# Token shift by the columns that transpositions write: an eight-core, three-part transformer block

**Trace summary.** One profiled execution on the slowest core, in us unless ns is written; L12 is line 12 of the kernel. 1 busy time (PEld: TensorE's weight loads), 2 busy tenths in 40 slices (PEclk: granted clock), 3 DMA queues, 4 the chain that ended last, 5 costly groups with the idle time before them and its releaser, 6 DMA issues.

```text
span 1136.9 us, 17101 instructions; the slowest of 8 cores (1131.5 to 1136.9 us)
## 1 busy us (share of the span) xinstructions
PE 889.6 (78%) x6022; PEld 746.1 (66%) x6022; DVE 652.2 (57%) x1832; ACT 516.6 (45%) x938; POOL 468.2 (41%) x533
## 2 busy tenths in 40 slices
PE   2368897999898995847788997993678877678896
PEld 1257786878787885837455555553557876666885
DVE  3656765656768662556787786014677434657432
ACT  2334454544565562313445666651345533334542
POOL 2775754646557630354211100026566124665121
PEclk9768999999999997977689998997789978888997
DMA  6400002000110003001000004000111010100000
GB/s 146 116 14 9 19 7 58 8 13 9 36 47 12 2 6 91 4 2 47 1 0 1 1 1 102 1 15 10 32 40 45 19 47 17 30 17 29 5 12 19
DMA packets 51236, 30.96 MB, mean 27 GB/s; under 512 B 30681, under 2 KB 46544, under 8 KB 51152
## 3 DMA queue, kind: packets, MB, share of 16 engines
q1 hardware_dynamic: 51152, 29.87, 10.2%
HBM read 25.73 MB, written 0.66 MB: 23 GB/s over the span
## 4 chain that ended last, share of the span: by engine, by line
PE 53%; DVE 17%; POOL 9%; issue 7%; ACT 7%; DMA 4%; SPq 2%; POOLq 0%; DVEq 0%; ACTq 0%
PE ffn_work_ps L714 9%; PE ffn_work_ps L715 8%; PE ffn_work_ps L716 8%; PE ffn_work_ps L722 5%; PE attn_st_ps L1648 4%; PE attn_o_ps L1683 3%; PE ffn_o_ps L782 3%; PE attn_s_ps L1665 3%; PE ffn_o_ps L780 3%; POOL ffn_inv L1236 2%; POOL ffn_qk_twice L1241 2%; PE ffn_st_ps L765 2%; POOL ffn_room L1228 2%; DMA ffn_staged<-in_L_ffn_wqkv 2%; DMA ffn_x_shift<-x_tile 2%
## 5 line engine op out<-in xcount | busy, mean ns | idle before, releaser
L1228 POOL TENSOR_TENSOR ffn_room<-ffn_room 128x512 f32<-128x512 f32 x53 | 68.2, 1288 | 137.4 <-DVE ffn_room L1094 137.4
L1265 POOL TENSOR_TENSOR ffn_actT_lo<-ffn_act,ffn_actT_hi 128x256 fp32r<-128x256 f32 (+1 forms) x84 | 57.5, 692 | 136.7 <-ACT ffn_actT_hi L1007 136.4
L714 PE MATMUL ffn_work_ps<-ffn_hnT_hi,ffn_w_hi 128*128 128x256 f32 (+1 forms) x336 | 99.0, 295 | 15.2 <-issue 4.9
L722 PE MATMUL ffn_work_ps<-ident,ffn_qk_twice 128*128 128x128 f32 x424 | 71.9, 334 | 44.3 <-POOL ffn_qk_twice L1241 24.3
L1241 POOL TENSOR_TENSOR ffn_qk_twice<-ffn_room,ffn_inv 128x1024 f32<-128x1024 f32 x53 | 102.9, 1962 | 2.1
L958 ACT ACTIVATE ffn_probs<-ffn_st_ps 128x512 f32<-128x512 f32 (+1 forms) x108 | 59.5, 558 | 89.5 <-PE ffn_st_ps L768 87.3
L2000 DVE CUSTOM_DVE_ANT_0 attn_s_ps<-attn_s_ps,attn_rough_mask 128x512 f32<-128x512 f32 (+3 forms) x160 | 91.1, 627 | 14.4 <-PE attn_s_ps L1665 14.3
L716 PE MATMUL ffn_work_ps<-ffn_hnT_hi,ffn_w_lo 128*128 128x256 f32 (+1 forms) x336 | 96.5, 288 | 0.0
L715 PE MATMUL ffn_work_ps<-ffn_hnT_lo,ffn_w_hi 128*128 128x256 f32 (+1 forms) x336 | 96.2, 287 | 0.0
L722 PEld LDWEIGHTS ffn_work_ps<-ident,ffn_qk_twice 128*128 128x128 f32 x424 | 61.9, 175 | 50.5 <-POOL ffn_qk_twice L1241 29.7
L1648 PE MATMUL attn_st_ps<-attn_qT,attn_kT 128*128 128x256 f32 x288 | 78.7, 357 | 5.3 <-ACT attn_probs L1835 5.0
(11 more groups left out here) (206 smaller groups left out, 2672.2 us busy)
## 6 DMA issues: line engine op xcount, KB each, us to landing
ffn_staged<-in_L_ffn_wqkv SPq DMA_DIRECT2D x16, 384.0 KB, 5.3
ffn_staged<-in_L_ffn_w SPq DMA_DIRECT2D x16, 341.0 KB, 3.3
ffn_rot<-in_rope_local SPq DMA_DIRECT2D x27, 128.0 KB, 3.6
ffn_x_shift<-x_tile SPq DMA_DIRECT2D x53, 63.5 KB
ffn_staged<-in_L_ffn_wo SPq DMA_DIRECT2D x8, 256.0 KB, 4.4
ffn_staged<-in_L_ffn_w SPq DMA_DIRECT2D x4, 384.0 KB, 3.9
x_tile<-in_L_attn_x SPq DMA_DIRECT2D x8, 128.0 KB, 4.0
ffn_staged<-in_L_ffn_w SPq DMA_DIRECT2D x4, 256.0 KB, 3.6
```

Source lines behind the costliest of these rows:

```text
L714: eng.matmul(out, ahi, bhi, start=(k == 0), stop=False)
L722: last = eng.transpose(bank[0:src.shape[1], m * P:(m + 1) * P], src, c["ident"][:, :])
L1228: eng.tensor_tensor(by_cos[:, g, :], by_cos[:, g, :], by_sin[:, g, :], ALU.add).then_inc(rope_sem, 1)
```

**Timings so far.**

- time, median of 3 runs: 1138.27 us (1138.04 to 1138.28)
- profiled execution: its own time, and the span of its slowest core: 1138.68 us, 1136.9 us
- busy in the span: PE, PEld, DVE, ACT, POOL: 889.6, 746.1, 652.2, 516.6, 468.2 us
- share of PE, DVE, POOL, issue, ACT, DMA in the chain that ended last: 53%, 17%, 9%, 7%, 7%, 4%
- mean granted TensorE clock of the cores: 0.887 to 0.893 of full speed
- DMA of `x_shift` in the chain that ended last: 2% of the span

**Reference program.**

```python
def shift_token(t):                      # the second half of the features comes from the token before
    t1, t2 = jnp.split(t, 2, axis=-1)
    t2 = jnp.pad(t2, ((0, 0), (1, 0), (0, 0)))[:, :-1]
    return jnp.concatenate([t1, t2], axis=-1)

def _layer(x, wqkv, qs, ksc, wo, lg, lb, w1, b1, w2, b2):
    h = shift_token(x)                   # the shift that is changed
    q, k, v = jnp.split(h @ wqkv, 3, axis=-1)
    ...                                  # heads, l2norm, rotary, window of 128 tokens
    x = x + local_attention(q, k, v) @ wo
    h = shift_token(x)                   # this one stays as it is
    h = (h - mu) / jnp.sqrt(var + 1e-05) * lg + lb
    a, g = jnp.split(h @ w1 + b1, 2, axis=-1)
    return x + (a * gelu(g)) @ w2 + b2

x = x + 0.5 * ffn(layernorm(x))          # phase ffn1, both layers
x = x + attn(layernorm(x))               # phase attn
x = x + 0.5 * ffn(layernorm(x))          # phase ffn2, both layers
```

**Patch.** For the shift ahead of the projections (stage H), no DMA is made any more. TensorE transposes three blocks into one PSUM bank in place of two: the second features of the tile before to columns 1 to 128, then the first features of the tile to columns 0 to 127 (over all but the last of those), then the second features of the tile to columns 129 to 256. Stage H waits for the additions that wrote `x_tile` and not for a copy. At the edge of a sequence a GpSimd multiplication by `edge_keep` goes to a new tile `x_kept` of 128 partitions. The shift ahead of the feed-forward (D2 to E1) keeps its DMAs. All three schedules have other offsets and turns, and SET stands earlier in ffn1.

```diff
             def wait_for_x(engine, n):
-                arrived = x_moved[slot(n)]
-                engine.wait_ge(arrived, base(arrived) + shifts(n) * (layer_of(n) + 1))
+                if layer_of(n):
+                    was = place[number[layer_of(n) - 1, tile_of(n)]]
+                    engine.wait_ge(work.freed(("z", *was)), work.turn(("z", *was)))
+                elif second:
+                    engine.wait_ge(*after.x_ready[tile_of(n) // 2])
+                else:
+                    engine.wait_ge(normalised.semaphore, normalised.value(n))
...
-                    if stage == "XN":
-
-                        if second:
-                            sp.wait_ge(*after.x_ready[tile_of(n) // 2])
-                        else:
-                            sp.wait_ge(normalised.semaphore, normalised.value(n))
-                        shift_x(n, x_moved)
                     if stage == "F2":
...
-                            elif not last_layer(tile):
-
-                                sp.wait_ge(work.freed(("z", n, t)), work.turn(("z", n, t)))
-                                shift_x(tile, x_moved)
...
-                        transposes((stage, n), [x_tok[:, slot(n), 0:P], x_shift[:, slot(n), :]])
+                        before = x_kept[:, :] if is_edge(n) else c["band"][:, P:2 * P] if tile_of(n) == 0 \
+                            else x_tile[:, tile_of(n) - 1, P:D]
+                        bank = work.fill(eng, (stage, n))
+                        for at, src in ((1, before), (0, x_tok[:, slot(n), 0:P]), (P + 1, x_tok[:, slot(n), P:D])):
+                            last = eng.transpose(bank[:, at:at + P], src, c["ident"][:, :])
+                        last.then_inc(work_ready, 1)
...
                         if stage == "E1":
                             wait_shifted(eng, n)
+                            eng.tensor_scalar(x_shift[0:32, t, :], x_shift[0:32, t, :], c["edge_keep"][0:32, 0:1], None,
+                                              ALU.mult).then_inc(edge_sem, 1)
                         else:
                             wait_for_x(eng, n)
-                        eng.tensor_scalar(x_shift[0:32, t, :], x_shift[0:32, t, :], c["edge_keep"][0:32, 0:1], None,
-                                          ALU.mult).then_inc(edge_sem, 1)
+                            eng.tensor_scalar(x_kept[:, :], x_tile[:, tile_of(n) - 1, P:D], c["edge_keep"][:, 0:1], None,
+                                              ALU.mult).then_inc(edge_sem, 1)
...
     "ffn1": {
         "from": 0.000, "pace": 1.000,
         "stages": [
-            ("X", -1.136), ("XN", -0.888), ("RT", 0.011), ("H", 0.593), ("RS", 0.796), ("A1", 1.105),
-            ("AN", 1.617), ("A2", 1.956), ("S", 2.307, 0), ("S", 2.498, 1), ("S", 2.583, 2), ("S", 2.839, 3),
-            ("M", 3.007), ("C", 4.335), ("PV", 4.802), ("D1", 5.190), ("D2", 5.538), ("E1", 6.029),
-            ("EN", 6.204), ("E2", 6.720), ("FA", 6.863), ("FB", 6.988), ("F2", 7.310)],
+            ("X", -1.225), ("XN", -0.888), ("RT", 0.006), ("H", 0.593), ("RS", 0.796), ("A1", 1.093),
+            ("AN", 1.617), ("A2", 1.917), ("S", 2.342, 0), ("S", 2.498, 1), ("S", 2.583, 2), ("S", 2.887, 3),
+            ("M", 3.007), ("C", 4.376), ("PV", 4.802), ("D1", 5.195), ("D2", 5.530), ("E1", 6.029),
+            ("EN", 6.275), ("E2", 6.706), ("FA", 6.890), ("FB", 7.023), ("F2", 7.312)],
...
         "once": [
-            ("TAIL", -1.500), ("SET", 1.500)],
+            ("TAIL", -1.566), ("SET", 0.778)],
...
     "ffn2": {
         "from": 24.000, "pace": 1.000,
         "stages": [
-            ("XN", 1.000), ("RT", -0.250), ("RS", 0.772), ("H", 1.432), ("A1", 1.773), ("AN", 2.211),
-            ("A2", 2.689), ("S", 2.905, 0), ("S", 3.186, 1), ("S", 3.441, 2), ("S", 3.611, 3), ("M", 3.891),
-            ("C", 5.179), ("PV", 5.573), ("D1", 5.896), ("D2", 6.444), ("E1", 6.868), ("EN", 6.961),
-            ("E2", 7.547), ("FA", 7.685), ("FB", 8.323), ("F2", 9.130)],
+            ("RT", -0.012), ("RS", 0.772), ("H", 1.226), ("A1", 1.844), ("AN", 2.344), ("A2", 2.770),
+            ("S", 3.109, 0), ("S", 3.267, 1), ("S", 3.492, 2), ("S", 3.692, 3), ("M", 3.898), ("C", 5.260),
+            ("PV", 5.654), ("D1", 5.977), ("D2", 6.525), ("E1", 6.949), ("EN", 7.042), ("E2", 7.571),
+            ("FA", 7.755), ("FB", 8.262), ("F2", 9.051)],
```

More of the change, by code:

```diff
@@ L173 @@
 STRETCHES = {
-    "ffn1": {"twice": (X1_AT, EARLY), "early": (EARLY, MID), "mid": (MID, LATE), "late": (LATE, PAD_AT)},
+    "ffn1": {"twice": (X1_AT, EARLY), "early": (EARLY, MID), "mid": (MID, LATE), "late": (LATE, PAD_AT),
+             "pad": (PAD_AT, TOP)},
     "attn": {"x1": (X1_AT, EARLY), "early": (EARLY, MID), "mid": (MID, 159072), "late": (159072, 206912),
@@ L177 @@
     "ffn2": {"o_tok": (X_AT, X_AT + 2048), "shift": (X1_AT, X1_AT + 3072), "early": (EARLY, MID), "mid": (MID, 142688),
-             "late": (142688, 206912), "top": (206912, PAD_AT), "pad": (PAD_AT, TOP)},
+             "late": (142688, 206400), "kept": (206400, 206912), "top": (206912, PAD_AT), "pad": (PAD_AT, TOP)},
 }
@@ L379, in local_block @@
             x_shift = sb("x_shift", [P, HELD, P])
+            sb.use("kept")
+            x_kept = sb("x_kept", [P, P])
             sb.use("top")
@@ L385, in local_block @@
         else:
+            sb.use("pad")
+            x_kept = sb("x_kept", [P, P])
             sb.use("twice")
@@ L471, in local_block @@
         set_once = sem("set_once")
-        x_moved = [sem(f"x_moved{t}") for t in range(FIRST, NT)]
         shifted = [sem(f"shifted{t}") for t in range(FIRST, NT)]
@@ L1052, in vector @@
                         eng.bn_aggr(x_mv[:, :], x_bn[:, :]).then_inc(x_mv_sem, 1)
-                    if stage == "XN" and not second:
+                    if stage == "XN":
                         eng.wait_ge(x_rstd_done.semaphore, x_rstd_done.value(n))
@@ L1289, in run @@
                     signals.leave(shifted[t], base(shifted[t]) + shifts(n) * L)
-                    signals.leave(x_moved[t], base(x_moved[t]) + shifts(n) * L)
                     signals.leave(rot_in[t], base(rot_in[t]) + 16 * L)
@@ L1314 @@
         "stages": [
[4 rows of a table removed]
[4 rows of a table added]
         "weights": [
-            ("qkv", 0.126, 0.435), ("o", 0.684, 5.006), ("1", 1.546, 6.009), ("2", 2.089, 7.829)],
+            ("qkv", 0.126, 0.435), ("o", 0.684, 5.156), ("1", 1.781, 6.009), ("2", 2.654, 7.829)],
         "turns": [
-            -0.060, 0.975, 2.049, 2.982, 3.959, 4.959, 5.959, 6.959, 8.143, 9.137, 10.165, 11.165, 12.171,
-            13.171, 14.173, 15.171],
+            -0.044, 0.991, 2.065, 2.972, 3.975, 4.975, 5.975, 6.975, 8.159, 9.153, 10.181, 11.181, 12.187,
+            13.187, 14.184, 15.182],
         "once": [
-            ("TAIL", -1.500), ("SET", 1.500)],
+            ("TAIL", -1.566), ("SET", 0.778)],
+        "extra": [
+],
     },
@@ L1329 @@
         "stages": [
[6 rows of a table removed]
[6 rows of a table added]
         "once": [
-            ("ONCE", -0.300), ("W", -0.200), ("SET", 2.600), ("WO", 4.200)],
+            ("ONCE", -1.269), ("W", 0.264), ("SET", 1.822), ("WO", 3.792)],
         "turns": [
             0.167, 0.951, 1.942, 3.027],
+        "extra": [
+],
     },
@@ L1343 @@
         "stages": [
[4 rows of a table removed]
[4 rows of a table added]
         "weights": [
-            ("qkv", -0.200, 0.000), ("o", 4.542, 3.488), ("1", 5.699, 5.458), ("2", 7.073, 5.759)],
+            ("qkv", -0.200, 0.000), ("o", 5.014, 3.488), ("1", 5.557, 3.854), ("2", 6.900, 6.163)],
         "turns": [
-            1.934, 2.997, 3.985, 5.028, 6.031, 7.028, 11.831, 12.825, 13.861, 14.922, 15.936],
+            1.934, 2.997, 3.985, 5.028, 6.030, 7.027, 11.830, 12.867, 13.860, 14.921, 15.958],
         "once": [
-            ("TAIL", 5.300), ("SET", 2.950)],
+            ("TAIL", 5.737), ("SET", 3.205)],
+        "extra": [
+],
     },
@@ L2210, in edge_tables @@
     keep = np.ones((P, 1), np.float32)
-    keep[0] = 0.0 if first_half else 1.0
+    keep[0] = keep[P - 1] = 0.0 if first_half else 1.0
     keys = np.arange(SW * P)[None, :]
```

**Outcome.** Run time went down by 2.7%.

The changed kernel takes 1107.16 us (median of 8 runs) beside 1139.16 us of the kernel before (median of 8): the ratio is 0.9727, with a 95% interval of 0.9709 to 0.9745, so about 31 us faster. The forecast was 1130.5 us.

A forecast was written before the change was run, and what follows sets the result against it. TensorE, busy 78% of the span, was taken to bound most of the kernel. 1138.3 - 6.3 (copies) - 5.3 (SET) + 4.0 (transpositions) = 1130.7 us; the forecast was 1130.5 us, range 1120 to 1139 us.

The forecast's parts named there:

- SET: ffn1's first tile: GpSimd's 2.66 + 2.74 us of filling, before the inverse root the first attention awaits, moves to idle time; 5.3 us gained.
- the reordering: Other stages of the schedules: new order can give or take some microseconds more; left at zero.
- The copies on the chain: ffn2: two DMA copies of 4.74 and 4.28 us leave the chain before the transpositions of H; 6.3 us gained.
- the first copy: ffn2, after the addition ending layer 0: the 4.74 us copy, for which TensorE idled 7.0 us; 5.4 us gained.
- The transpositions: Stage H: a third transposition for each of 27 turns, 6.1 us on TensorE, 53 to 78% on the path; 4 us lost.
- the strongest objection: All 6.1 us hit busy TensorE, weight waits swallow SET's gain, ffn2 gaps open: about 1143 us; slower by over 0.2%: chance 0.11.

**Why the prediction was wrong.**

The forecast was faster, 1138.3 to 1130.5 us, by 6.3 us for two copies that leave the chain in the second network, 5.3 us for filling two constant tiles earlier, less 4 us for further transpositions, and zero for the reordering (these terms give 1130.7). The kernel went to 1107.16 us (ratio 0.9727, interval 0.9709 to 0.9745).

**The main cause is the order of the stages, most of it by itself and the rest with the copies out of its way.** With the three new plans alone and every copy kept, five cores whose clock was that of the changed kernel took 1107.4 to 1108.7 us, where the cores of the kernel before took 1133.2 us in median and those of the changed kernel 1102.4. So about 25 us of some 31 are the order's alone. With the new shift and the old plans, one core took 1132.3 us at a mean clock of 0.893, where it had taken 1131.8 at 0.889: nothing. Once the order is new, the missing copies give about 5 us more.

**The step that failed was to leave the reordering at zero**, though the diff moved nearly every stage and only part of it was read.

- The largest single piece was two numbers of the attention's plan, the places of its weight loads and of their first use. Before, the loads stood in the sync engine's order behind a copy that waited for an addition until 436 us. ScalarE stood 8.0 us for them, VectorE's next feed-forward operand came behind the use of the weights, and TensorE worked 1.75 us out of 13.4. Its granted clock was 1.00 before that stand and 0.58 in the next 14.6 us of work, near the lower of its two levels, 1.2 GHz. That agrees with the Trainium skill, page "TensorE: Matmul & The Clock Gate", section "What's actually happening": the clock is gated down by default and activity releases it. The stretch around it took 47.1 to 47.6 us on all eight cores before and 31.8 to 31.9 after. With those two numbers alone changed it took 35.4 us on the eight cores (of sixteen, in two executions) that had a clock of 0.90 in it, and with those two alone put back in the changed kernel 46.5 to 46.7. So they are worth 11.9 us in the old plan and 14.8 in the new. One core, whose clock from there on was that of the kernel before, kept the step to the last addition, within 0.7 us. The whole times of the two numbers alone, 0.9895 (0.9787 to 1.0003) and 0.9942 (0.9875 to 1.0009), are too wide to show it.
- ffn2's plan was worth 5 us with the copies kept (0.9956, interval 0.9936 to 0.9977) and 17.6 us without them (0.9882, interval 0.9847 to 0.9916, with ffn2's old plan in the changed kernel, against 0.9727). About half of the difference has a place. With the copies kept, the fifth tile's copy was issued only after a weight load that waited until 820 us, and from the fourth tile's transposition to the fifth's the cores took 30.2 us in median, 24.3 in the changed kernel. What the other 6 or 7 us are made of wasn't isolated, nor was another offset for the copies tried.

**The copies on the chain: 6.3 us forecast, none won by the shift alone.** The prediction took 5.4 us for the first copy, as TensorE had idled 7.0 us for it. Without it the transposition of that tile came 4.7 us earlier, but that of the next tile was level with before (0.1 us late). TensorE's other transpositions started at 951.57 us and not 951.66, since the POOL product that they need ended just below the copy; of 6.7 us for which TensorE stood there on core 0, 5.5 remained. The step that failed is the reading of a wait as a gain without asking which wait is next under it. The worth of taking the copies out was elsewhere: they were bound to the sync engine's order, and the new plan could not move around them.

**SET: 5.3 us forecast; seen at the start, not followed to the end.** The lead of core 0 is 5.1 us at the third tile of ffn1, and 1.2 us with SET alone put back, so 3.9 us are SET's (3.5 in the median of the eight cores). The whole lead sinks to 1.3 us at 430 us, before the loads. The mechanism was right and the term too large even there. How much of it is left at the end the runs don't tell: with SET put back the ratio is 0.9693 (0.9613 to 0.9773) beside 0.9727, with no sign of a loss.

**The transpositions: 4 us forecast as lost, none seen.** With the shift alone, core 0 is 2.0 us ahead after 12 of ffn1's additions, and 0.5 us behind at the end, for all 27 further transpositions and the copies taken away together. Their own cost wasn't measured apart; it is small, or cancelled by the missing waits.

**The range and the strongest objection.** The range began at 1120 us, with some us kept for the order; the kernel came out 13 us below it. The rival that was priced was a slower kernel; what came was a gain four times the forecast, 31 us and not 7.8. That the direction was right is in part luck, as it came mostly by a term put at zero.

**To carry to other kernels.**

Where every engine issues in the order of one plan, a wait in a queue holds up all behind it: look at each phase change for loads that stand behind a wait of another kind, and at what the engine that needs them holds back in turn. Before a wait is counted as a gain, find the next one under it in the same stretch; a move that takes a dependence out of an ordered queue may give nothing until the plan is laid anew, so the two are to be tried together and apart. A diff that moves many offsets can't be put at zero: compare at least the orders of each queue at the seams of the phases.

**What the hardware showed that was not expected.**

A stand of TensorE was followed by slow work. It worked 1.75 us in 13.4 us, which is 11.7 us of standing. After it 79 matmuls took 14.6 us at a granted clock of 0.58, and steps of the chain that take 0.12 us at 1.00 (L716 at 465.2 us) took 0.21 us (the same line at 458.9 us). At 1.00 the same 14.6 us would be about 8.5 (14.6 x 0.58), an estimate, so about 6 us more. Stand and slow work together are about 18 us. What the runs gave back of it was 11.9 us in the old plan, where the clock still fell to 0.80 and 0.64 for 12 us without the long stand, and 14.8 us in the new one, where it stayed at 1.00; the other 3 us aren't placed.

A copy within SBUF of 63.5 KB took 4.5 and 5.4 us from the end of its issue to landing in the two chains of core 0 shown.
